# Four of sixteen depthwise-convolution units moved to TensorE with diagonal tap matrices

## The diff under test

Units 1, 4, 9 and 12 are convolved on TensorE; units 9 and 11 no longer go to GpSimd, and twelve units stay on VectorE. For a unit on TensorE, ScalarE copies the raw sums from PSUM to SBUF in fp32. TensorE then multiplies this copy by three 128 x 128 fp32 diagonal matrices, one for each tap, with the copy shifted by a token for the side taps, into the same two banks. ScalarE makes the diagonals from the identity, three for each of two blocks of hidden columns, and adds the bias in the SiLU, which reads PSUM. The orders of ScalarE, VectorE and TensorE are written anew.

```diff
-        ON_POOL = (9, 11)
-        SILU_ORDER = [0, 1, 2, 3, 4, 5, 6, 7, 8, 10, 9, 12, 11, 13, 14, 15]
+        ON_TENSOR = (1, 4, 9, 12)
+        DIAGONALS = (1, 4)
+        SILU_ORDER = [0, 2, 1, 3, 5, 4, 6, 7, 8, 10, 9, 11, 13, 12, 14, 15]
...
         def wait_banks(eng, n):
 
-            if n in ON_POOL:
-                eng.wait_ge(side_taps_done, on_pool(n))
+            if n in ON_TENSOR:
+                eng.wait_ge(silu_count, silu_done(n))
             else:
-                eng.wait_ge(unit_convolved, n + 1 - on_pool(n))
+                eng.wait_ge(unit_convolved, ON_VECTOR.index(n) + 1)
...
-            convolve(ON_POOL[0])
-            to_half(0)
-            to_half(1)
-            convolve(ON_POOL[1])
-            for f in range(2, HC):
+            for f in range(HC):
                 to_half(f)
...
+            def diagonals(n):
+
+                if n == 0:
+                    act.wait_ge(z_summed, STEPS)
+                    act.wait_ge(parts_turned, STEPS)
+                for k in range(3):
+                    f = DIAGONALS[n]
+                    act.activation(tap_diagonals[:, n, k, :], ident[:, :], ACT.Copy, scale=conv_scaled[:, f, k:k + 1]).then_inc(diagonals_made, 1)
+
+            def copy_unit(n):
+                k = ON_TENSOR.index(n)
+                act.wait_ge(unit_summed, n + 1)
+                if k >= 2:
+                    act.wait_ge(half_convolved, 2 * k - 2)
+                act.activation(unit_raw[k % 2], unit_banks(n), ACT.Copy).then_inc(middle_tap_done, 1)
...
+            copy_unit(1)
+            diagonals(0)
+            middle_tap(2)
+            silu(0)
+            middle_tap(3)
+            magnitudes(0)
+            silu(2)
+            magnitudes(2)
+            copy_unit(4)
+            diagonals(1)
+            silu(1)
+            magnitudes(1)
+            middle_tap(5)
+            silu(3)
+            magnitudes(3)
+            middle_tap(6)
+            silu(5)
+            magnitudes(5)
+            silu(4)
+            magnitudes(4)
+            middle_tap(7)
+            silu(6)
+            magnitudes(6)
+            middle_tap(8)
             silu(7)
             magnitudes(7)
-            middle_tap(9)
+            copy_unit(9)
+            silu(8)
             middle_tap(10)
-            silu(8)
             magnitudes(8)
             evac_scale(0)
-            middle_tap(11)
             silu(10)
-            middle_tap(12)
             magnitudes(10)
             silu(9)
             magnitudes(9)
+            middle_tap(11)
+            copy_unit(12)
+            silu(11)
+            magnitudes(11)
             middle_tap(13)
+            silu(13)
+            magnitudes(13)
             silu(12)
             magnitudes(12)
             middle_tap(14)
-            silu(11)
-            magnitudes(11)
-            silu(13)
             middle_tap(15)
...
+            def convolve(n, halves=(0, 1)):
+                k = ON_TENSOR.index(n)
+                d = DIAGONALS.index(n % HC)
+                pe.wait_ge(middle_tap_done, n + 1)
+                pe.wait_ge(diagonals_made, 3 * d + 3)
+                raw, dst = unit_raw[k % 2], unit_banks(n)
+                for half in halves:
+                    a, z = half * BLK, (half + 1) * BLK
+                    pe.matmul(dst[:, a:z], tap_diagonals[:, d, 1, :], raw[:, a:z], start=True, stop=False)
+                    left, right = max(a, 1), min(z, S - 1)
+                    pe.matmul(dst[:, left:z], tap_diagonals[:, d, 0, :], raw[:, left - 1:z - 1], start=False, stop=False)
+                    pe.matmul(dst[:, a:right], tap_diagonals[:, d, 2, :], raw[:, a + 1:right + 1], start=False, stop=True).then_inc(half_convolved, 1)
...
-            for n in range(2, HC + 1):
-                unit(n)
-            unit(HC + 1)
-            unit(HC + 2)
+            unit(2)
+            unit(3)
+            convolve(1)
+            unit(4)
+            unit(5)
+            convolve(4)
+            unit(6)
+            unit(7)
+            unit(8)
+            unit(9)
             turn_peaks(0)
-            unit(HC + 3)
+            unit(10)
+            convolve(9, (0,))
             scale_rows(0)
...
+            convolve(9, (1,))
+            unit(11)
+            unit(12)
+            convolve(12)
+            down2(0, 0)
+            down2(0, 1)
+            unit(13)
+            unit(14)
+            unit(15)
+            down2(0, 2)
+            down2(0, 3)
+            down2(0, 4)
+            down2(0, 5)
             turn_peaks(1)
```

More of the change, by code:

```diff
@@ L228, in moe_bitnet_program @@
         CONV = len(conv)
-        side = [[wdec[:, o * D:o * D + S] for o in pair] for pair in ((0, 4), (12, 16))]
+        unit_raw = [wdec[:, o * D:o * D + S] for o in (0, 4)]
         qT = [h_cut[:, :, :].rearrange("p a b -> p (a b)").rearrange("p (f t) -> p f t", f=HC),
@@ L241, in moe_bitnet_program @@
         zT = wdec[0:K, 24 * D:26 * D].rearrange("p (v t) -> p v t", v=2)
+        tap_diagonals = wdec[:, 16 * D:22 * D].rearrange("p (n k m) -> p n k m", n=4, k=3)
         gelu_once = sb("gelu_once", [P, 1], F32)
@@ L260, in moe_bitnet_program @@
         STEPS = NT // PAIR
-        ON_POOL = (9, 11)
-        SILU_ORDER = [0, 1, 2, 3, 4, 5, 6, 7, 8, 10, 9, 12, 11, 13, 14, 15]
+        ON_TENSOR = (1, 4, 9, 12)
+        DIAGONALS = (1, 4)
+        SILU_ORDER = [0, 2, 1, 3, 5, 4, 6, 7, 8, 10, 9, 11, 13, 12, 14, 15]
         RAISES = [n for n in SILU_ORDER if n % HC]
-        ON_VECTOR = [n for n in range(B * HC) if n not in ON_POOL]
+        ON_VECTOR = [n for n in range(B * HC) if n not in ON_TENSOR]
         constants_made = sem("constants_made")
@@ L357, in moe_bitnet_program @@
         middle_tap_done = sem("middle_tap_done")
-        side_taps_done = sem("side_taps_done")
+        diagonals_made = sem("diagonals_made")
         unit_convolved = sem("unit_convolved")
-        unit_convolved_pool = sem("unit_convolved_pool")
+        half_convolved = sem("half_convolved")
         silu_count = sem("silu_count")
@@ L382, in unit_before @@
             return max(m for m in range(n) if (m % 4 if m < HC else m % 2) == (n % 4 if n < HC else n % 2))
-        def on_pool(n):
-            return sum(m <= n for m in ON_POOL)
         def conv_of(n):
-            return gact[n // HC][:, n % HC, :] if n in ON_POOL else conv[ON_VECTOR.index(n) % CONV]
+            return unit_banks(n) if n in ON_TENSOR else conv[ON_VECTOR.index(n) % CONV]
         def silu_done(*units):
@@ L396, in wait_convolved @@
         def wait_convolved(eng, n):
-            if n in ON_POOL:
-                eng.wait_ge(unit_convolved_pool, on_pool(n))
+            if n in ON_TENSOR:
+                eng.wait_ge(half_convolved, 2 * ON_TENSOR.index(n) + 2)
             else:
-                eng.wait_ge(unit_convolved, n + 1 - on_pool(n))
+                eng.wait_ge(unit_convolved, ON_VECTOR.index(n) + 1)
         def wait_banks(eng, n):
-            if n in ON_POOL:
-                eng.wait_ge(side_taps_done, on_pool(n))
+            if n in ON_TENSOR:
+                eng.wait_ge(silu_count, silu_done(n))
             else:
-                eng.wait_ge(unit_convolved, n + 1 - on_pool(n))
+                eng.wait_ge(unit_convolved, ON_VECTOR.index(n) + 1)
         hid_bank = (2, 3, 6, 7)
@@ L627, in _ @@
                                                 ).then_inc(results_gathered[s % RING], 16)
[L630 to L635, removed]
             def to_half(f):
@@ L816, in middle_tap, with silu @@
                                bias=conv_bias[:, f:f + 1], scale=conv_scaled[:, f, 1:2]).then_inc(middle_tap_done, 1)
-                if n in ON_POOL:
-                    side_taps(n)
-            def side_taps(n):
-                f = n % HC
[L823 to L830, removed]
+            def diagonals(n):
[11 more added lines that the diff above has]
+                act.activation(unit_raw[k % 2], unit_banks(n), ACT.Copy).then_inc(middle_tap_done, 1)
+            def silu(n):
+                f = n % HC
                 wait_convolved(act, n)
-                act.activation(gact[n // HC][:, n % HC, :], conv_of(n), ACT.Silu).then_inc(silu_count, 1)
+                if n in ON_TENSOR:
+                    act.activation(gact[n // HC][:, f, :], conv_of(n), ACT.Silu, bias=conv_bias[:, f:f + 1]).then_inc(silu_count, 1)
+                else:
+                    act.activation(gact[n // HC][:, f, :], conv_of(n), ACT.Silu).then_inc(silu_count, 1)
             def magnitudes(n):
@@ L866, in _ @@
             front(STEPS + 1)
-            middle_tap(1)
-            for n in range(2, HC + 1):
-                silu(n - 2)
-                middle_tap(n)
-                magnitudes(n - 2)
+            copy_unit(1)
[22 more added lines that the diff above has]
+            middle_tap(8)
             silu(7)
             magnitudes(7)
-            middle_tap(9)
+            copy_unit(9)
+            silu(8)
             middle_tap(10)
-            silu(8)
             magnitudes(8)
```

(37 more changed lines are left out.)

## The program it belongs to

```python
def act_quant(x):
    scale = 127.0 / jnp.clip(jnp.max(jnp.abs(x), axis=-1, keepdims=True), 1e-05)
    return jnp.clip(jnp.round(x * scale), -128, 127) / scale
...
h = bit_linear(x, w1)                                        # quantised x, ternary w1
h = depthwise_conv1d(h.transpose(0, 2, 1), conv_w, conv_b)   # 3 taps along the tokens, per hidden column
h = h.transpose(0, 2, 1)
h = jax.nn.silu(h)
return bit_linear(h, w2)                                     # quantised per token over all 1024 columns
```

## Baseline

| what | value |
|---|---|
| time of the kernel before, median of 3 | 443.22 us |
| the profiled execution: its time, its span | 441.27 us, 439.8 us |
| busy in the span: PE, DVE, ACT, POOL | 343.0, 288.8, 222.4, 112.6 us |
| busy in 350 to 360 us: PE, DVE, ACT | 9.29, 9.71, 9.97 us |
| busy in 360 to 370 us: PE, DVE, ACT | 3.77, 9.89, 9.40 us |
| busy in 390 to 400 us: PE, DVE, ACT, POOL | 6.46, 8.78, 9.90, 4.42 us |
| busy in 400 to 410 us: PE, DVE, ACT, POOL | 4.81, 9.93, 5.57, 1.59 us |

### Its profile

How to read it: one execution, slowest core, us unless ns; L and a number is a source line. 1 busy time by engine, 2 the same in 40 slices (tenths; PEclk the granted TensorE clock), 3 DMA queues, 4 the chain that set the end, 5 groups by cost and what they waited for, 6 DMA issues and landing times.

```text
span 439.8 us, 10485 instructions
## 1 busy us (share of the span) xinstructions
PE 343.0 (78%) x3231; PEld 263.2 (60%) x3232; DVE 288.8 (66%) x664; ACT 222.4 (51%) x452; POOL 112.6 (26%) x145
## 2 busy tenths in 40 slices
PE   4999965179999999999999999318688672757473
PEld 4366751168988998889988999314353330424352
DVE  2321179946874577656775556544987699779977
ACT  3242374325653455446543444423474798697262
POOL 1033262131122222212222220277750000441100
PEclk9985556569999999999999999855796998698598
DMA  7961113334441444141115210123320000012105
GB/s 215 412 225 50 48 51 109 105 133 146 143 143 55 149 143 132 47 143 48 48 48 187 94 40 24 37 83 104 101 83 1 0 1 0 1 48 72 50 23 191
DMA packets 31000, 41.06 MB, mean 93 GB/s; under 512 B 6086, under 2 KB 26502, under 8 KB 30854
## 3 DMA queue, kind: packets, MB, share of 16 engines
q1 hardware_dynamic: 26758, 30.34, 20.6%
q0 software_dynamic: 4224, 10.49, 7.8%
HBM read 26.08 MB, written 12.64 MB: 88 GB/s over the span
## 4 chain that ended last, share of the span: by engine, by line
PE 57%; DVE 19%; issue 8%; POOL 7%; ACT 3%; DMA 3%; SPq 1%; POOLq 0%; DVEq 0%; ACTq 0%
PE ps L1434 19%; PE ps L1450 19%; POOL w_area L625 7%; DVE peak L1210 3%; PE ps L1320 3%; DVE early L1229 3%; PE ps L1335 2%; PE ps L1329 2%; PE ps L1517 2%; PE ps L1312 2%; DVE early L1200 2%; PE ps L1405 2%; DVE wdec L1200 1%; DVE x_sb L1237 1%; PE ps L1301 1%
## 5 line engine op out<-in xcount | busy, mean ns | idle before, releaser
L736 ACT ACTIVATE early<-ps,b_now 128x128 f32<-128x128 f32 x256 | 80.0, 363 | 101.1 <-PE ps L1434 96.9
L1434 PE MATMUL ps<-early,w_area 128*128 128x128 f16 x1536 | 93.1, 222 | 5.7 <-issue 4.9
L1434 PEld LDWEIGHTS ps<-early,w_area 128*128 128x128 f16 x1536 | 89.2, 99 | 10.5 <-issue 9.2
L1450 PE MATMUL ps<-w_area,early 128*128 128x256 f16 x768 | 90.1, 273 | 0.1
L1450 PEld LDWEIGHTS ps<-w_area,early 128*128 128x128 f16 x768 | 73.0, 98 | 10.1 <-DVE early L1091 1.8
L1091 DVE TENSOR_TENSOR early<-early 128x256 f16<-128x256 f32 x128 | 54.6, 426 | 4.4
L1089 DVE CAST early<-early 128x256 f16<-128x256 f32 x128 | 37.2, 291 | 26.7 <-ACT early L736 25.9
L1517 PE MATMUL ps<-h_tok,w1qT 128*128 128x512 f16 x128 | 33.1, 411 | 19.8 <-DVE early L1202 13.7
L625 POOL DMA_INDIRECT w_area<-y_rows,slot x32 | 34.4, 1075 | 30.4 <-POOLq L618 20.9
L586 POOL COPY token_now<-slot_token 128x1 int32 (+1 forms) x32 | 9.5, 296 | 125.4 <-PE ps L1405 107.3
L589 POOL DMA_INDIRECT early<-h_rows,token_now x32 | 33.2, 1037 | 24.3 <-POOL token_now L586 24.3
(11 more groups left out here) (220 smaller groups left out, 537.0 us busy)
## 6 DMA issues: line engine op xcount, KB each, us to landing
w_area<-in_L_ffn_W_dram SPq DMA_DIRECT2D x8, 1024.0 KB, 5.3
y_rows<-early SPq DMA_DIRECT2D x32, 128.0 KB, 1.7
y_rows<-x_sb SPq DMA_DIRECT2D x4, 1024.0 KB
wdec<-in_L_cond_W_dec_dram SPq DMA_DIRECT2D x1, 3855.0 KB, 17.1
x_sb<-in_x_dram SPq DMA_DIRECT2D x4, 512.0 KB, 5.3
h_rows<-h_cut SPq DMA_DIRECT2D x4, 512.0 KB, 2.9
wdec<-in_L_ffn_w_dram SPq DMA_DIRECT2D x2, 1024.0 KB, 6.8
h_cut<-early POOLq DMA_DIRECT2D x8, 256.0 KB, 2.2
```

Of the source, the lines that this page charges most:

```text
L736: ins = act.activation(g32[v][:, f * P:(f + 1) * P], hidden(f), ACT.Gelu, bias=b1_now[:, u, f:f + 1], scale=1.0 / W_SCALE)
L1434: ins = pe.matmul(dst, w[u][:, c * F + f * P:c * F + (f + 1) * P], xgT[v][:, (part_x * DC + c) * P:(part_x * DC + c + 1) * P], start=(m == ...
L1450: ins = pe.matmul(ps[:, 4 + v, 0:D], g[v][:, f * P:(f + 1) * P], w[u][:, WN + f * D:WN + (f + 1) * D], start=(f == 0 and m == 0), stop=(f ...
```

## Forecast, written ahead of the run

VectorE was taken to set the pace before; in the new kernel, chained waits for banks behind in-order TensorE lose 3 us in the first half plus 9 in the second, about 12 us: 454 us, range 445 to 463 us.

## Measured

Slower: a run takes 4.4% more time than it did.

The changed kernel takes 460.89 us (median of 4 runs, 456.92 to 462.37), the kernel before 442.01 us beside it (median of 4, 437.96 to 444.65): a ratio of 1.0445, with a 95% interval of 1.0329 to 1.056. It is slower by 18.9 us. Medians are of all runs, while ratios leave out the runs in a slower state. The profiled execution took 461.92 us, with a span of 460.4 us.

What follows compares the result with a forecast made beforehand.

Steps and rivals of the forecast that it cites:

- The direction and the mechanism: Routed layer's end onward: convolutions fit TensorE's idle time but hold bank pairs longer, TensorE in order; slower by over 1% 0.80.
- The cost of a convolution: fp32 convolution on TensorE: three times 1024 columns, about 5.5 us a unit against 1.73 us for its sum.
- The saving on VectorE: Two units taken from VectorE, two passes of 1.28 us per unit: 5.1 us saved there.
- The term for the first half: From about 346 us to the first turn of the peaks: turn near 383 us instead of 379.74, 3 us lost.
- The term for the second half: Between the two turns of the peaks: about 45 us where they lay 35.6 us apart, 9 us lost.
- The tail behind the second turn: From the second turn of the peaks to the end: stays as before.
- The strongest other side: Routed layer's end onward: bank waits overlap, VectorE stays the pace, 5.1 us saved, about 439 us; no separate chance given.

Runs made afterwards that it cites:

- bf16 taps and two changes of order: Against the changed kernel: bf16 copies and diagonals, SiLU of 1 before copy of 4, SiLU and magnitude of 12 before middle tap of 13; 448.05 us, ratio 1.016.

## Review

### Why the prediction was right, and where it was too small

The main cause of the 18.9 us is the order of the new lists around a pair of PSUM banks. A unit that TensorE convolves gives its banks back only with its SiLU, TensorE takes its list in order, and at three of the four moved units the lists held that SiLU, or the convolution ahead of it, up. With the same fp32 convolutions and nothing left out, three changes in the order of the lists, which bring the SiLUs of units 1, 9 and 12 forward and with 9 also its copy and convolution, took the kernel from 1.0445 to 1.0101 times the time before (interval 1.0036 to 1.0167), and the gap between the two turns of the peaks from 47.2 to 34.6 us, where the kernel before has 35.6 us. Part of that gain came through TensorE's clock, and no run separates it from the waits: the same work on TensorE in the two stretches from the last copy of turned tokens to the second turn took 64.3 us of busy time in the changed kernel and 54.0 us with the three changes.

The Trainium skill says of the engines in "PSUM — Partial Sum Buffer", section "Engine vs sequencer instructions", that ScalarE and VectorE take their queues strictly in order, and matmuls start and complete in program order. The trace agrees: in the changed kernel unit 6, whose banks VectorE had left at 354.3 us, started at 372.52 us, right behind the convolution of 4 that stands ahead of it.

- **The direction and the mechanism held.** The prediction said that the convolutions fit TensorE's idle time but hold a pair of banks longer, and that TensorE in order would make the next units wait: 454 us in a range of 445 to 463 us, with 0.80 on slower. It was 460.89 us, inside the range but 7 us above the forecast: about 12 us of loss were forecast and 18.9 us measured.
- **The cost of a convolution held.** It was put at about 5.5 us a unit, and each is six matmuls of 0.86 us, 5.15 us. The Trainium skill gives four passes through the array for true fp32 ("FP8 and Floating Point Precision", "TensorE Precision Notes"); the trace agrees, as the same matmul in bf16 took 0.22 us.
- **The saving on VectorE held, and was worth nothing.** The forecast was 5.1 us, and its busy time fell by 4.7 us; but its waits for middle taps in the stretch of the units rose from about 3.4 to 27.7 us.
- **The term for the first half was mis-sized.** The prediction had the first turn of the peaks near 383 us, 3 us later than before; it came at 388.21 us, 8.5 us later, although the last copy of turned tokens began 1.2 us earlier than in the kernel before. The steps that the sum lists (units 2 and 3 through the ScalarE passes behind unit 6) end at about 381 us when they are added up from its rows, so the measured turn lies some 7.5 us behind them. The largest part is the clock: every sum was priced at 1.73 us, as at TensorE's full clock, but units 2 and 3 took 5.30 us for the two, 1.8 us more, and unit 5, after 3.08 us of idle time, took 3.57 us, again 1.8 us more. The next two fp32 matmuls took 1.71 and 1.18 us instead of 0.86 us each, so that the two convolutions together came to 0.5 us more than their price. The start was put at about 346 us, but units 2 and 3 began at 347.38 us, 1.4 us later (348.61 us in the kernel before). And 2.3 us lie between the last magnitude and the turn, for VectorE's last maximum and its work on unit 8 ahead of it, which the sum did not list. ScalarE's passes gave 0.5 us back.
- **The term for the second half was slightly small.** From turn to turn 45 us were forecast and 47.2 us measured, 11.6 us over before instead of 9. The chain was the forecast one: unit 10 and its half convolution, the SiLU of 9, units 11 and 12, the convolution of 12, two down products, unit 13 through its magnitude, then the SiLU of 12, and only then unit 14. Units 10 and 14 ran at the lower clock, at 3.14 and 3.58 us.
- **The tail behind the second turn stayed**, as forecast: 25.0 us against 24.5 us.
- **The strongest other side did not come, not even with the waits removed.** It was that with overlapping waits VectorE would keep the pace and give 439 us, 4 us better than the 443 us it counted from. With three changes of order the time was still 1.0% over before, and with bf16 taps besides, which round four units, it could not be told from before (ratio 1.0033, interval 0.9983 to 1.0083).

How much of the loss is length and how much order cannot be split into two sums, since both act on the same waits. With the copies and diagonals in bf16, in the changed kernel's order, it took 450.20 us, and with only the SiLUs of units 1 and 12 brought forward 449.47 us; with both it took 448.05 us. A short convolution makes a wait behind it short, and a good order makes the wait vanish. Once the order is good, the length is worth about 3 us by the ratios with fp32 and with bf16 taps in the order of the three changes, 1.0101 and 1.0033, and 1.1 us by the medians; the intervals overlap, so neither figure is clear of the noise. One piece of these gains is not shown to come from either edit: units 2 and 3 took 5.30 us in the profiled execution of the changed kernel and 3.61 us in those of all the kernels derived from it, 1.7 us less, ahead of every place where an edit changed a list.

Open is why the kernel with bf16 taps and the three changes of order is not faster than before, though VectorE has 5.4 us less to do in it. Its two stretches of units come to 66.2 us against 67.9 us, a gain of only 1.7 us. Its trace shows sums that still wait 6.3 us for the SiLUs of units 1 and 4, and a VectorE that still waits 7.4 us for middle taps, against about 3.4 us before; no run removed these waits. In its profiled execution the part ahead of the units also ended 2.6 us later than in the kernel before, and one execution each does not tell whether the change has a part in that.

### What to carry to other kernels

When a step moves to another engine, write down when it gives its buffer back and who waits for that buffer next, and put the releasing step (here the SiLU) in its engine's list right where its input becomes ready. Busy times tell whether the work fits; the order of the lists tells whether it overlaps. A forecast made by chaining such lists by hand got the direction and about 12 of the 18.9 us; sums placed behind a wait can run at the lower clock, so price them at both levels.

### What the runs showed of the hardware

In the changed kernel TensorE's clock made the waits dearer. A unit's eight matmuls took 1.74 us behind a convolution that ran without a gap, and 3.57 us, about the 1.2 GHz level against 2.4 GHz, behind 3.08 us of idle time. In the changed kernel the granted clock was 0.84 in the first stretch; with three changes of order it was 1.00 there and 0.96 in the second stretch. The lower clock did not simply follow the length of the wait ahead: units 2 and 3 took 5.30 us in the changed kernel and 3.61 us in the kernels derived from it, behind the same wait of 1.21 us, and with bf16 taps and two changes of order a sum behind 3.53 us of idle time took 1.89 us, the full clock.
